# Attention back ends and mixing products moved to later units, output products lagging by up to three steps, and two of eight mask steps placed behind the second root

## The edit

GpSimd does six mask steps, then the first root of the second layer norm, then the other two steps and the copy. The mask's factor gets a `min` with one ahead of its `max`. The normalisation, transposition and statistics of attention groups 2 and 3 move to later places in round 0. In rounds 1 to 4 the transposes of `r` move behind the outputs of unit 2, the scores to unit 3, the last product (`mix_out`) to unit 0 of the next round, and the copies around them on ScalarE and VectorE move with them. Unit 1 computes one output step, units 2 and 3 two, and unit 0 the three that are left of the round before. The way back of the mixed tokens uses bank `b2` in place of `b1`.

```diff
 BITS = 8
+MASK_FIRST = 6
 MW = T + P
...
         touch = sb("touch", [P, 1])
+        one = sb("one", [P, 1])
         nhalf = sb("nhalf", [P, TILES])
...
             nc.gpsimd.memset(minus[:], -1.0).then_inc(cleared, 1)
+            nc.gpsimd.memset(one[:], 1.0).then_inc(cleared, 1)
             nc.gpsimd.memset(rd[:, :, 0:1], 0.0).then_inc(cleared, 1)
-            pool.wait_ge(cleared, 4)
+            pool.wait_ge(cleared, 5)
...
             def a_norm(n):
...
             def mask_step(n):
...
-                nc.gpsimd.tensor_scalar(factor[:, n % 2, :], bits[:, n, :], gpow[:, n:n + 1], None,
-                                        ALU.max).then_inc(factor_ready, 1)
+                nc.gpsimd.tensor_scalar(factor[:, n % 2, :], bits[:, n, :], one[:], gpow[:, n:n + 1],
+                                        ALU.min, ALU.max).then_inc(factor_ready, 1)
                 pool.wait_ge(factor_ready, n + 1)
...
             pool.wait_ge(bits_in, 16)
-            for n in range(BITS):
+            for n in range(MASK_FIRST):
                 mask_step(n)
-            pool.wait_ge(mask_steps, BITS)
-            nc.gpsimd.tensor_copy(mask[:, T:MW], mask[:, 0:MW - T]).then_inc(mask_ready, 1)
...
             def a_shift_of(g):
...
             a_norm(GROUPS)
+            for n in range(MASK_FIRST, BITS):
+                mask_step(n)
+            pool.wait_ge(mask_steps, BITS)
+            nc.gpsimd.tensor_copy(mask[:, T:MW], mask[:, 0:MW - T]).then_inc(mask_ready, 1)
             a_norm(GROUPS + 1)
...
             def unit(i, q, post):
...
                     rsqrt(0, i)
-                if post == "mix" and q == 2:
+                if post == "attention" and q in (1, 2):
...
+                    a_norm(GROUPS + 1 + q)
+                    a_shift_of(1 + q)
+                if post == "mix" and q == 3:
                     pool.wait_ge(r_ready, i)
...
                     low(i, 2 * q + 1)
-                if post == "attention" and q in (0, 1):
...
-                    a_norm(GROUPS + 2 + q)
-                    a_shift_of(2 + q)
...
             def round_(i, post, more=True):
...
                 hi = xh[:, bass.ds(GROUPS + i - 1, 1), :].rearrange("p a t -> p (a t)")
-                nc.scalar.copy(hi, b1[:]).then_inc(xh_ready, 1)
+                nc.scalar.copy(hi, b2[:]).then_inc(xh_ready, 1)
...
             def unit(i, q, post, fd=False, take=False):
                 n = UNITS * i + q
-                silu_inner(i, q)
-                if post == "mix" and q == 2:
+                if fd and q == 2:
+                    net_high(i - 1)
+                if post == "mix" and q == 3:
                     act.wait_ge(rd_done, i)
                     nc.scalar.copy(rd[:, :, 1:], b1[:].rearrange("p (b t) -> p b t", b=BPG)).then_inc(rd_ready, 1)
+                silu_inner(i, q)
                 high(i, 2 * q, inner_acts, 2 * n + 2)
...
                     a_gathered(GROUPS - 1)
-                if post == "attention" and q:
-                    a_high(q)
-                if fd and q == 1:
-                    net_high(i - 1)
-                if post == "mix" and q == 1:
-                    normalise(0, r, xm, r_ready, i)
-                if post == "mix" and q == 3:
-                    act.wait_ge(zd_done, i)
-                    nc.scalar.copy(zd[:], b1[:]).then_inc(zd_ready, 1)
                 if isinstance(i, int) and i == ROUNDS - 1 and q == UNITS - 1:
...
                 silu_leaf(i, q)
+                if post == "attention" and q:
+                    a_high(q)
+                high(i, 2 * q + 1, leaf_acts, n + 1)
+                if post == "mix" and q == 3:
+                    act.wait_ge(zd_done, i)
+                    nc.scalar.copy(zd[:], b1[:]).then_inc(zd_ready, 1)
+                if post == "attention" and q in (1, 2):
+                    a_normalise(1 + q)
+                if post == "mix" and q == 1:
+                    normalise(0, r, xm, r_ready, i)
                 if take:
                     take_ffn(i)
-                high(i, 2 * q + 1, leaf_acts, n + 1)
-                if post == "attention" and q in (1, 2):
-                    a_normalise(1 + q)
                 if post == "mixed":
...
             dve.wait_ge(columns_in, 16)
-            dve.wait_ge(cleared, 4)
+            dve.wait_ge(cleared, 5)
...
             def decide(i, q):
...
                 lo = xl[:, bass.ds(GROUPS + i - 1, 1), :].rearrange("p a t -> p (a t)")
-                nc.vector.tensor_tensor(lo, b1[:], hi.bitcast(F32), ALU.subtract).then_inc(ffn_in_ready, 1)
+                nc.vector.tensor_tensor(lo, b2[:], hi.bitcast(F32), ALU.subtract).then_inc(ffn_in_ready, 1)
...
             def unit(i, q, post, fd=False):
+                decide(i, q)
+                if fd and q == 2:
+                    net_low(i - 1)
                 if post == "mix" and q == 3:
...
                                             ALU.add).then_inc(xn_ready, 1)
-                decide(i, q)
+                    statistics(1, xn, xn_ready, i - 1)
                 if post == "mix" and q == 1:
...
                     statistics(0, xm, xm_ready, i)
-                if post == "mixed":
-                    statistics(1, xn, xn_ready, i - 1)
                 if post == "store" and q == 1:
+                    if isinstance(i, int) and i == GROUPS + 1:
...
+                        dve.wait_ge(xs_ready, GROUPS)
                     old = xs[:, bass.ds((i - GROUPS - 1) * TILES, TILES), :]
                     ffn_out(i, old, old, final_ready)
+                if post == "attention" and q in (1, 2):
+                    a_stats_of_residual(1 + q)
+                if post == "attention" and q == 3:
+                    a_low(2)
+                if post == "attended":
+                    a_low(3)
                 right_side(i, q)
...
                 leaves(i, q)
+                if post == "attention" and q == 1:
+                    a_low(1)
                 if post == "attention" and q in (0, 1):
                     a_residual(2 + q)
-                    a_stats_of_residual(2 + q)
-                if post == "attention" and q:
-                    a_low(q)
-                if fd and q == 1:
-                    net_low(i - 1)
...
             def round_(i, post, fd=False, more=True):
...
                 if more:
-                    unit(i + 1, 0, "mixed" if post == "mix" else None)
+                    unit(i + 1, 0, {"mix": "mixed", "attention": "attended"}.get(post))
...
                 round_(i, "mix", fd=True)
...
-            dve.wait_ge(xs_ready, GROUPS)
             round_(GROUPS + 1, "store", fd=True)
...
             pe.wait_ge(penalty_in, 16)
-            pe.wait_ge(cleared, 4)
+            pe.wait_ge(cleared, 5)
...
             def three_pass(bank, hi, lo, rhi, rlo, start, stop):
...
             def mix_scores(i):
...
                 pe.wait_ge(rd_ready, i)
+                pe.wait_ge(ffn_in_ready, GROUPS + i - 1)
                 for b, bank in enumerate((b2, b0)):
...
             def net_back(i):
                 pe.wait_ge(ln2_ready, i)
-                transposes(b1, ln2, fd_done)
+                transposes(b2, ln2, fd_done)
...
             def unit(i, q, post, fd=False):
...
                     a_output(2)
+                if post == "mixed":
+                    mix_out(i - 1)
                 logits(i, q, 2)
...
-                        pe.wait_ge(ffn_in_ready, GROUPS)
+                        pe.wait_ge(ffn_in_ready, 2)
                     ffn_to_tokens(i)
+                if post == "mix" and q == 3:
+                    mix_scores(i)
                 penalise(i, q)
...
                     a_back(1)
+                if q == 0:
+                    for t in (5, 6, 7):
+                        outputs(i - 1, t)
+                    return
+                if q > 1:
+                    outputs(i, 2 * q - 3)
+                if post == "attention" and q > 1:
+                    a_back(q)
+                if post == "mix" and q == 3:
+                    mix_values(i)
+                outputs(i, 2 * q - 2)
+                if post == "attention" and q == 1:
+                    a_output(3)
+                if fd and q == 1:
+                    net_back(i - 1)
                 if post == "mix" and q == 2:
                     pe.wait_ge(r_ready, i)
-                    pe.wait_ge(ffn_in_ready, GROUPS + i - 1)
+                    pe.wait_ge(ffn_in_ready, GROUPS)
                     transposes(b1, r, rd_done)
-                if post == "mix" and q == 3:
-                    mix_values(i)
-                before = (i, 2 * q - 2) if q else (i - 1, STEPS - 2)
-                outputs(*before)
-                if post == "attention" and q == 1:
-                    a_output(3)
-                if post == "attention" and q > 1:
-                    a_back(q)
-                if fd and q == 1:
-                    net_back(i - 1)
-                outputs(before[0], before[1] + 1)
-                if post == "mix" and q == 2:
```

(8 more changed lines are left out.)

## The computation

```python
x = x + attention(layernorm(x))        # softmax over scores of rank 64, no mask
x = x + ffn(layernorm(x))              # W_in 2040 x 128, W_out 128 x 2040
x = x + mixing(layernorm(x))
x = x + ffn(layernorm(x))

# ffn: 8 trees of 255 nodes; only nodes on the decided path count
logits = x @ W_in.T + b_in
moves = logits > 0                     # walks each tree from root to leaf
out = (silu(logits) * on_path) @ W_out.T

# mixing: a causal, decaying product, written chunk by chunk in the reference
gamma = sigmoid(decay)
reads[t] = sum over s < t of gamma**(t - 1 - s) * (r[t] . r[s]) * (r[s] @ W_write.T)
out = r + exp(log_alpha) * reads @ W_read.T      # r is the normalised input
```

## Where the time went without the edit

| what | value |
|---|---|
| median of three timed runs | 279.65 us (279.61 to 280.77) |
| the profiled execution's own time | 280.9 us |
| its span in the trace | 279.1 us |
| TensorE matmuls busy | 254.8 us (91%) |
| VectorE, ScalarE, GpSimd busy | 175.4, 191.4, 200.4 us |
| mean granted TensorE clock | 0.975 |
| twelve output matmuls (two steps) on the chain of waits | 2.80 us |
| the starts of such pairs in a store round (237.26, 243.30, 249.34) | 6.04 us apart |
| ScalarE in a unit: two Silu of one tile, one of two tiles, two roundings | 0.686, 1.058, 1.051 us each |

### Its profile

One profiled execution on the slowest core, in us unless ns is written; L12 is line 12 of the kernel. 1 busy time (PEld: TensorE's weight loads), 2 busy tenths in 40 slices (PEclk: granted clock), 3 DMA queues, 4 the chain that ended last, 5 costly groups with the idle time before them and its releaser, 6 DMA issues.

```text
span 279.1 us, 3722 instructions
## 1 busy us (share of the span) xinstructions
PE 254.8 (91%) x1160; PEld 197.1 (71%) x1176; DVE 175.4 (63%) x381; ACT 191.4 (69%) x291; POOL 200.4 (72%) x157
## 2 busy tenths in 40 slices
PE   7899369899999899899998999899989999999994
PEld 2578358677777688678775778678767777778762
DVE  3987274986667456755766556754766656666563
ACT  2298243989769568796479568777587767677871
POOL 2489922499767977877696868787767887876780
PEclk9799859999999999999999999999999999999999
DMA  7900000000000000000000000000010001001001
GB/s 222 372 0 4 0 0 0 0 4 0 0 1 2 0 0 0 2 1 0 0 0 0 0 0 0 0 0 0 2 39 0 0 2 38 0 0 40 0 0 38
DMA packets 5197, 5.35 MB, mean 19 GB/s; under 512 B 384, under 2 KB 4672, under 8 KB 4928
## 3 DMA queue, kind: packets, MB, share of 16 engines
q1 hardware_dynamic: 4672, 4.78, 5.0%
q10 hardware_dynamic: 512, 0.40, 0.5%
HBM read 4.14 MB, written 1.05 MB: 19 GB/s over the span
## 4 chain that ended last, share of the span: by engine, by line
PE 49%; POOL 23%; DVE 10%; issue 9%; ACT 3%; DMA 2%; another core or an unknown queue 1%; POOLq 1%; SPq 0%; DVEq 0%
PE ps L910 18%; POOL al L331 11%; PE ps L872 6%; PE ps L874 6%; PE ps L873 6%; POOL mask L291 4%; PE ps L906 3%; POOL factor L286 3%; POOL brs L324 2%; DVE side L667 2%; DMA xs<-in_x 2%; PE ps L787 2%; DVE stats L560 2%; ACT ah L479 1%; DVE dec L659 1%
## 5 line engine op out<-in xcount | busy, mean ns | idle before, releaser
L331 POOL TENSOR_TENSOR al<-act_buf,ah 128x1024 fp32r<-128x1024 f32 x63 | 150.3, 2398 | 47.1 <-ACT ah L479 46.8
L465 ACT ACTIVATE act_buf<-ps,col_sb 128x512 f32<-128x512 f32 x64 | 43.5, 686 | 57.9 <-PE ps L906 36.0
L479 ACT CAST ah<-act_buf 128x1024 fp32r<-128x1024 f32 x63 | 66.2, 1051 | 2.1
L872 PE MATMUL ps<-xh,win_lo 128*128 128x512 f32 (+1 forms) x128 | 57.7, 451 | 0.0
L910 PE MATMUL ps<-ah,wout_lo 128*128 128x512 f32 x128 | 51.9, 406 | 0.0
L910 PE MATMUL ps<-ah,wout_hi 128*128 128x512 f32 x128 | 50.6, 395 | 0.0
L873 PE MATMUL ps<-xl,win_hi 128*128 128x512 f32 (+1 forms) x128 | 50.5, 395 | 0.0
L874 PE MATMUL ps<-xh,win_hi 128*128 128x512 f32 (+1 forms) x128 | 50.5, 395 | 0.0
L684 DVE SCALAR_TENSOR_TENSOR act_buf<-ps,col_sb,side 128x512 f32<-128x512 f32 x64 | 45.1, 747 | 3.1 <-DVE side L674 2.2
L910 PE MATMUL ps<-al,wout_hi 128*128 128x512 f32 x128 | 40.9, 399 | 3.8 <-POOL al L331 3.8
L659 DVE TENSOR_SCALAR dec<-ps,col_sb 128x512 bf16<-128x512 f32 x32 | 24.0, 749 | 25.4 <-PE ps L874 21.2
(11 more groups left out here) (108 smaller groups left out, 307.7 us busy)
## 6 DMA issues: line engine op xcount, KB each, us to landing
xs<-in_x SPq DMA_DIRECT2D x4, 256.0 KB, 4.7
act_buf<-in_w_in SPq DMA_DIRECT2D x1, 1024.0 KB, 7.4
act_buf<-in_w_out SPq DMA_DIRECT2D x1, 1024.0 KB, 9.3
out_tokens<-xs SPq DMA_DIRECT2D x3, 256.0 KB, 2.3
bits<-in_bits_c SPq DMA_DIRECT2D x1, 576.0 KB, 10.2
sq_sb<-in_squares ACTq DMA_DIRECT2D x1, 256.0 KB, 4.4
out_tokens<-xs SPq DMA_DIRECT2D x2, 128.0 KB, 1.9
qk_sb<-in_q_k ACTq DMA_DIRECT2D x1, 64.0 KB, 3.4
```

The costliest lines, as they stand in the source:

```text
L331: nc.gpsimd.tensor_tensor(al[:, a, :, :], act_buf[:, a, :, :], ah[:, a, :, :].bitcast(F32), ALU.subtract).then_inc(low_ready, 1)
L465: nc.scalar.activation(act_buf[:, t % ABUF, j, :], ps[j][:], ACT.Silu, bias=bias[:, 4 * q + j:4 * q + j + 1]).then_inc(inner_acts, 1)
L479: nc.scalar.copy(ah[:, a, :, :], act_buf[:, a, :, :]).then_inc(high_ready, 1)
L872: nc.tensor.matmul(bank, lo, rhi, start=start, stop=False)
```

## Measured

Slower: a run takes 2.1% more time than it did.

| | before | after |
|---|---|---|
| median | 279.98 us (279.61 to 280.77) | 286.22 us (285.46 to 290.8) |
| ratio, with 95% interval | | 1.021 (1.016 to 1.026) |
| span in the trace | 279.1 us | 283.5 us |
| TensorE matmuls busy | 254.8 us | 253.6 us |

One of the four executions of the kernel after, 290.8 us at a mean clock of 0.965, was in a slow state: it is in the median of 286.22 us but not in the ratio, and the other three took 285.46 to 286.91 us.

A forecast was written before the change was run, and what follows sets the result against it. TensorE sets the pace, so only its idle stretches and the tail can give time. Gains of 3.7 + 1 + 5 + 1.4 = 11.1 us lead to 268.5 us, with a range from 264 to 273.5.

The forecast's parts named there:

- The mask behind the root: Ahead of the tree rounds: with two mask steps and the copy behind it, the root starts 3.7 us earlier.
- the term for the clock: Behind TensorE's idle stretch ahead of the tree rounds: a shorter one may keep some at 2.4 GHz, estimated 1 us.
- The mixing rounds and round 0: Round 0 and the four mixing rounds: shorter TensorE waits give 5 us together.
- the waits for `r` and for the decisions: On TensorE: those for `r` (3.7 us) go, and most of those for the decisions (3.1 us).
- the sentence on the scores: In the mixing: scores and `mix_out` no longer wait close behind their copies; no separate size given.
- another copy, `zd`: On ScalarE, behind two roundings and a Silu: may hold `mix_out` by some 0.4 us a round.
- The last output step: At the end: one output step, put off to where TensorE waits for the last leaf, gives 1.4 us.
- The strongest way to a slower kernel: Lag ties ScalarE's buffers to TensorE: half a microsecond lost in 32 units, 284.5 us; slower by over 0.5%: 0.04.

## Afterwards

### Why the prediction was wrong

The changed kernel took 286.22 us against 279.98; forecast were 268.5 us, with a range of 264 to 273.5, as the sum of three gains: 4.7 us ahead of the tree rounds, 5 us in round 0 and the mixing rounds, 1.4 us at the end.

**The main cause of the outcome.** In rounds 2 to 4 a round takes 33.95 us in the mean where it took 30.88. Two instructions stand at places in their engine's order where what they wait for comes late, and all that stands behind them waits too. The larger: TensorE computes the mixing's scores ahead of the penalty of unit 3, and they need `rd`, ScalarE's copy of the transposed input, which stands behind the Silu of the leaves and the second rounding of unit 2. TensorE waits 7.5 us for it in four rounds. With the copy moved ahead of those two, and nothing else, rounds 3 and 4 are 2.1 us shorter each and the kernel takes 278.05 us, 8.2 less. The smaller: VectorE's subtraction of the returned input stands ahead of the masking (`right_side`, `left_side`) in unit 2 and waits 3.8 us for ScalarE, which holds up the second Silu of the unit by 1.7 us. With the subtraction alone moved behind the masking of the leaves, a round that keeps its clock takes 1.83 us less and the kernel 283.94 us, 2.3 less; TensorE then ran at 1.2 GHz in parts of rounds 0, 2 and 4. With both moved the kernel takes 272.21 us, 2.7% below the kernel before.

**The mask behind the root (forecast 3.7 us, and 1 us by the clock): the sum was close, the term for the clock was not.** The tree rounds start 4.3 us earlier. In the kernel before with nothing but two mask steps and the copy put behind the root, they start 4.2 us earlier, and the median goes from 280.56 to 276.95 us. TensorE's hole is 2.50 us instead of 6.58, and the clock granted from 37 to 42 us is 0.89 instead of 0.50. But the root itself starts 4.3 us earlier (31.07 in place of 35.40 us), and from there to round 0 it takes 8.63 us where it took 8.62 (8.42 with the mask steps moved alone). So the root's start gave nearly all of it, and these stretches leave 0.2 us at most for the clock. That 4.7 us were nearly met is in part luck: the first term was some 0.5 us too low and the second 0.8 us or more too high.

**The mixing rounds and round 0 (forecast 5 us won): the step that failed.** It said that the waits for `r` and for the decisions go, and that the scores no longer wait close behind their copies. The waits for `r` did go, 3.7 us of them. Those for the decisions hardly did, though the forecast said that statistics and residuals no longer stand ahead of them: they came to 3.1 us before and 2.9 after. One of 1.3 us in round 5 went. In round 0 two waits had taken 1.8 us, and now one takes 2.9: a subtraction that waits 2.4 us for ScalarE, and a residual, stand ahead of that decision on VectorE. And the sentence on the scores was the opposite of what came. It moved the consumer on TensorE and gave no account of where the copy stands in ScalarE's order. In round 3 TensorE has finished unit 3's first three logit tiles at about 157 us, while ScalarE ends the work of unit 2 at 158.33 and only then starts the copy. TensorE runs a unit ahead of ScalarE, and an operand that ScalarE supplies at the end of its work for one unit is late for the middle of TensorE's next. The forecast did see this for another copy, `zd`, and gave it 0.4 us a round; that wait did not come (no matmul of TensorE waits for it, and weight loads wait 0.9 us in all), and the same reckoning was not made for `rd`. The place of the subtraction on VectorE, ahead of `right_side`, was in the diff and was put at nothing, without a reason.

**The last output step (forecast 1.4 us): held at the end, and not seen where it came from.** From the first matmul of the last unit to the end it is 14.69 us after and 14.63 us before, with one more output step inside, so the step is free there. It was taken out of round 0, which is only 0.3 us shorter (27.83 for 28.13 us), with the longer wait for a decision in it.

**The strongest way to a slower kernel (284.5 us, by the lag of the outputs).** The time came out near it by luck: with two output steps in each unit again, and all else as changed, rounds 3 and 4 still take 33.98 us and the kernel 285.89. ScalarE was the engine named, but its buffers were not what held it; its order was.

**What was too high beside it.** With copy and subtraction both moved, the kernel is still 3.7 us above the forecast. By its trace, laid beside that of the kernel before, it wins 4.5 us ahead of round 0, 0.3 in round 0, 3.7 in rounds 1 to 4 and 0.6 in round 5 (the profiled execution of the kernel before was about 1 us above its median, so this comes to more than the medians differ by). So round 0 and the mixing rounds give 4.0 us in place of 5, and that has the step taken out of round 0 in it, which was to give 1.4 more. Waits of 2.9 us for the decision in round 0 and of 0.7 to 0.8 us for the Silu in each mixing round are left; what each costs was not tried.

### What to carry to other kernels

When a product is moved to an emptier place, follow its operand through the order of the engine that makes it, not only its own: the question is what that engine has still to do when the consumer arrives, with both engines' real lead over each other read from the timeline. An instruction of side work belongs behind the last instruction of the main chain that it does not feed; the subtraction waited 3.8 us where it stood ahead of the masking that the next Silu needed, and 0.2 us behind it. And before a change of many parts is judged by its sum, lay the rounds side by side: the start of each round showed within one table that a good part and a bad part were in it.

### What the runs showed of the hardware

A clock that falls can take back what an edit gives, and the length of one wait does not tell whether it falls. With the subtraction moved alone, TensorE waited 1.9 us at the same place in rounds 2, 3 and 4, and ran at 1.2 GHz behind it in rounds 2 and 4 (granted clock 0.66 from 124 to 129 and from 189.5 to 194.5 us) and at 2.4 GHz in round 3; the changed kernel had waits of 2.09 us there and kept 1.00. In round 0 one had a clock of 0.72 from 55 to 60 us and the other 1.00, with waits of 2.94 and 2.92 us. One run of the four had a mean clock of 0.988 in place of 0.970 and took 281.15 us, where the others took 283.83 and more. Why it fell in one and not in the other is open.

On GpSimd the mask's factor became faster by having a second operation: with `max` alone it took 0.917 us for 128x256 from bf16 to float32, with `min` and then `max`, and both scalars read from tiles, 0.553 us.

```profile
L286 POOL TENSOR_SCALAR factor<-bits,gpow x8: 915/917/926, 17.4 to 33.4; 128x256 f32<-128x256 bf16 x8
...
L289 POOL TENSOR_SCALAR factor<-bits,one,gpow x8: 552/553/2660, 17.5 to 33.7; 128x256 f32<-128x256 bf16 x8
```

These are the views of that line in the kernel before and after: shortest, median and longest in ns. The longest after, 2.66 us, is the one that ran beside VectorE's subtraction over 128x2048 float32 (26.36 to 28.63 us).
